# Two adjacency passes with counted ranks: an earlier first tile, a reordered end of the first pass, finer turns in the rank stage

**Profile.** One profiled execution on the slowest core, in us unless ns is written; L12 is line 12 of the kernel. 1 busy time (PEld: TensorE's weight loads), 2 busy tenths in 40 slices (PEclk: granted clock), 3 DMA queues, 4 the chain that ended last, 5 costly groups with the idle time before them and its releaser, 6 DMA issues.

```text
span 738.6 us, 20704 instructions
## 1 busy us (share of the span) xinstructions
PE 711.0 (96%) x8320; PEld 386.9 (52%) x8320; DVE 515.8 (70%) x468; ACT 369.8 (50%) x711; POOL 45.2 (6%) x58
## 2 busy tenths in 40 slices
PE   5899999999999999899999999999999999999996
PEld 2355565554555655565665655564444444455553
DVE  2999999999999999643546454565255255378784
ACT  1144444444444444577777777774124124377773
POOL 1111111111111011000000000000000000000000
PEclk9999999999999999999999999999999999999998
DMA  8799999999999999779999999999999999564601
GB/s 278 299 359 385 364 369 393 365 378 390 364 377 389 358 385 377 284 240 349 344 348 338 364 347 356 344 355 386 385 386 373 383 385 370 208 225 145 202 14 71
DMA packets 35366, 240.63 MB, mean 326 GB/s; under 512 B 3904, under 2 KB 4224, under 8 KB 14464
## 3 DMA queue, kind: packets, MB, share of 16 engines
q1 hardware_dynamic: 35328, 240.06, 86.7%
HBM read 225.63 MB, written 14.42 MB: 325 GB/s over the span
## 4 chain that ended last, share of the span: by engine, by line
PE 66%; DVE 19%; DMA 9%; issue 4%; ACT 1%; SPq 0%; DVEq 0%
PE psum L550 23%; PE psum L525 16%; DVE halves L800 13%; DMA adj<-adj_rows 8%; PE psum L591 7%; PE psum L427 6%; PE psum L595 6%; DVE halves L792 4%; PE psum L451 2%; PE psum L454 2%; PE psum L411 1%; PE psum L494 1%; DMA w_bytes<-x_cols 1%; PE psum L503 1%; DVE halves L863 1%
## 5 line engine op out<-in xcount | busy, mean ns | idle before, releaser
L427 PE MATMUL psum<-adj,e_now 128*64 128x512 f32 x800 | 222.6, 604 | 0.2 <-DMA adj<-adj_rows 0.2
L800 DVE TENSOR_TENSOR_SCAN halves<-halves 128x2560 bf16<-128x2560 bf16 x40 | 220.8, 5521 | 1.4
L550 PE MATMUL psum<-adj,t 128*64 128x256 f32 (+1 forms) x1280 | 211.2, 433 | 0.7 <-ACT hT L687 0.6
L653 ACT ACTIVATE w_bytes<-psum 128x512 f32 (+1 forms) x200 | 119.1, 597 | 169.6 <-PE psum L454 169.4
L451 PEld LDWEIGHTS psum<-minus_ident,halves 128*64 128x64 bf16 x1600 | 104.0, 111 | 80.7 <-issue 34.4
L451 PE MATMUL psum<-minus_ident,halves 128*64 128x128 bf16 x1600 | 123.1, 221 | 9.8 <-DVE halves L800 9.6
L454 PE MATMUL psum<-big_ident,halves 128*64 128x128 bf16 x1600 | 122.9, 221 | 0.0
L454 PEld LDWEIGHTS psum<-big_ident,halves 128*64 128x64 bf16 x1600 | 99.7, 111 | 43.2 <-issue 39.3
L871 DVE TENSOR_SCALAR halves<-adj 128x2560 bf16<-128x2560 f32 x40 | 59.6, 1493 | 89.3 <-DMA adj<-adj_cols 50.6
L550 PEld LDWEIGHTS psum<-adj,t 128*64 128x64 f32 x1280 | 83.0, 137 | 52.4 <-issue 46.1
L595 PE MATMUL psum<-halves,rank_w 128*64 128x256 bf16 x800 | 106.0, 273 | 0.0
(11 more groups left out here) (78 smaller groups left out, 407.9 us busy)
## 6 DMA issues: line engine op xcount, KB each, us to landing
adj<-adj_rows SPq DMA_DIRECT2D x80, 1280.0 KB, 8.3
adj<-adj_cols SPq DMA_DIRECT2D x80, 1280.0 KB, 8.1
adj<-w_spill SPq DMA_DIRECT2D x10, 1280.0 KB, 6.0
w_spill<-stage SPq DMA_DIRECT2D x20, 320.0 KB, 8.8
w_spill<-hi_mid SPq DMA_DIRECT2D x20, 320.0 KB, 8.6
w_bytes<-x_cols SPq DMA_DIRECT2D x2, 640.0 KB, 7.1
X<-x_rows SPq DMA_DIRECT2D x1, 1280.0 KB, 9.5
out_rows<-X SPq DMA_DIRECT2D x1, 1152.0 KB, 4.2
```

The lines of the kernel that those rows point to most:

```text
L427: last = nc.tensor.matmul(bank(c // 2)[low_row:low_row + D, :], e_now[:, i, :], adj[:, s, k * CHUNK:(k + 1) * CHUNK], start=first and i == ...
L550: last = nc.tensor.matmul(bank(H_BANK)[upper * D:(upper + 1) * D, c0:c1], t[:, UNIT * g + b, :], adj[:, g % RING, b * CHUNK + c0:b * CHUNK ...
L653: nc.scalar.activation(w_bytes[:, bass.ds(pair * (BLOCKS * P) + at * CHUNK, CHUNK)], bank(turn_bank(at)), ACT.Relu).then_inc(row_bytes, 1)
L800: nc.vector.tensor_tensor_scan(halves[:, 2 + half, :], halves[:, half, :], halves[:, half, :], before, ALU.add, ALU.max).then_inc(row_coun ...
```

**Old kernel.**

| what | value |
|---|---|
| time, median of 3 runs | 740.88 us (739.46 to 741.88) |
| the profiled execution: its time, its span | 740.35 us, 738.6 us |
| busy over the span: PE, DVE, ACT, POOL | 711.0, 515.8, 369.8, 45.2 us |
| DMA | 240.63 MB, mean 326 GB/s; 299 GB/s in the second of 40 slices |
| first pass, 60 to 290 us: PE, DVE, ACT busy, DMA share and rate | 225.31, 228.20, 98.51 of 230 us; 0.96, 375 GB/s |
| rank stage, 325 to 485 us: PE, DVE, ACT busy, DMA share and rate | 159.31, 78.92, 115.52 of 160 us; 0.99, 349 GB/s |
| f32 weight loads of `adj_times_t` (L550), mean of one | 137 ns |

**Task.**

```python
# layer 0 (W, diag, par differ for users and items)
e = par[0] * par[1] * (diag[:, None] * x @ W) + x
h = adj @ (adj.T @ e)
out = layernorm(h) * gamma + beta + x
x = layernorm(x + out)
# layer 1
mask = (adj != 0)
rank = cumsum(mask, axis=1)
deg = rank[:, -1:]
k = minimum(deg, 100)
pos = rank - (deg - k)
w = mask * where(pos > 0, 0.5 ** (k - pos), 0)
x = layernorm(x + w @ (x @ weight) + bias)
```

**Change tried.** Three things are done. The first adjacency tile is loaded ahead of all other inputs, and VectorE masks and counts it before the e work; for that w0 and xwT move to other buffers, and TensorE runs 16 matmuls on constants while the inputs load. In the last pair of the first pass the adjacency matmuls of the last two tiles come without turns between them, the turns of the first half follow, then the turning of t, and the turns of the second half come last; the copies to `t` go from VectorE to ScalarE, which makes them before it writes the last row bytes. In the rank stage each half of 256 columns is followed by one pair of f32 products of 128 columns; before, two halves were followed by one pair of 256 columns.

```diff
@@ -57,8 +57,9 @@
 
 
 LEFT, RIGHT, BOTH = (0, HALF), (HALF, CHUNK), (0, CHUNK)
-B_PRODUCTS = (((0, 0, LEFT), (1, 1, LEFT)), ((0, 0, RIGHT), (1, 1, RIGHT)), ((2, 0, LEFT), (3, 1, LEFT)),
-              ((2, 0, RIGHT), (3, 1, RIGHT)), ((4, 0, LEFT), (4, 1, RIGHT)))
+QUARTERS = tuple((q * P, (q + 1) * P) for q in range(CHUNK // P))
+B_PRODUCTS = tuple(((b, 0, q), (b + 1, 1, q)) for b in (0, 2) for q in QUARTERS)
+B_PRODUCTS += tuple(((4, 0, QUARTERS[q]), (4, 1, QUARTERS[q + 2])) for q in range(2))
 COLUMNS = ((0, D), (D, 2 * D))
 
 
@@ -115,6 +116,7 @@
 LAST_UNIT = finish(CHUNKS - 1) + 7
 E_STEPS0 = 2
 CONSTS = 14
+WARM = 16
 NORM_STEPS = 20
 LAST_STEPS = 8
 
@@ -160,8 +162,8 @@
         eps = sb("eps", [P, 1], F32)
 
         xT = w_bytes[0:D, 0:4 * N].bitcast(F32)
-        w0 = t[0:D, 0:2, :].rearrange("p two d -> p (two d)")
-        xwT = halves[:, 0:2, :].rearrange("p s c -> p (s c)").bitcast(F32)
+        w0 = low[0:D, 0:4, :].rearrange("p four d -> p (four d)").bitcast(F32)
+        xwT = t[:, :, :].rearrange("p b d -> p (b d)")
 
         more_stage = hi_mid[:, 0:PAIRS, :].rearrange("p b d -> p (b d)").bitcast(U8)
 
@@ -176,7 +178,6 @@
             return psum[:, b * CHUNK:(b + n) * CHUNK]
 
         H_BANK, TURN_BANK, Z_BANK = 5, 6, 7
-        T_BANKS = (5, 6, 7, 2, 3)
 
 
         def turn_bank(at):
@@ -267,22 +268,22 @@
 
         @block.sync
         def _(sp):
+            TILE = P * WIDE
+            rows_flat = adj_rows.rearrange("n p c -> (n p c)")
+            cols_flat = adj_cols.rearrange("j g p c -> (j g p c)")
+
+            def load_tile(source, at, s):
+                sp.dma_start(adj[:, s, :], source[bass.ds(at, TILE)].rearrange("(p c) -> p c", p=P))\
+                    .then_inc(adj_in[s], 16)
+
+            load_tile(rows_flat, 0, 0)
             sp.dma_start(w0, w_layer0).then_inc(w0_in, 16)
             for i in range(2):
                 half = slice(i * N // 2, (i + 1) * N // 2)
                 sp.dma_start(xT[:, half], x_cols[:, half]).then_inc(xT_in[i], 16)
             for dst, src in ((nodes[:, :], per_node), (pars[:, :], pars_rep), (X[:, :, :], x_rows)):
                 sp.dma_start(dst, src).then_inc(inputs_in, 16)
-
-            TILE = P * WIDE
-            rows_flat = adj_rows.rearrange("n p c -> (n p c)")
-            cols_flat = adj_cols.rearrange("j g p c -> (j g p c)")
-
-            def load_tile(source, at, s):
-                sp.dma_start(adj[:, s, :], source[bass.ds(at, TILE)].rearrange("(p c) -> p c", p=P))\
-                    .then_inc(adj_in[s], 16)
-
-            for s in range(RING):
+            for s in range(1, RING):
                 load_tile(rows_flat, s * TILE, s)
 
             for dst, src in ((reps[:, :, :], rows_rep), (w1[:, :], w_layer1)):
@@ -299,8 +300,10 @@
                         sp.wait_ge(row_masks, masked[s])
                     load_tile(rows_flat, at[s], s)
 
-            sp.wait_ge(row_masks, 2 * PAIRS)
             for g in range(RING):
+                if g < 2:
+
+                    sp.wait_ge(row_masks, 2 * PAIRS - 1 + g)
 
                 sp.wait_ge(tiles_used, A_TILES + g - RING + 1)
                 load_tile(cols_flat, g * TILE, g)
@@ -391,8 +394,13 @@
         @block.tensor
         def _(pe):
 
+            pe.wait_ge(consts_made, CONSTS)
+
+
+            for _ in range(WARM):
+                nc.tensor.matmul(bank(Z_BANK), minus_ident[:, :], shift[:, :].to_broadcast([P, CHUNK]),
+                                 start=True, stop=True)
             pe.wait_ge(w0_in, 16)
-            pe.wait_ge(consts_made, CONSTS)
             def turn_xw(k):
                 pe.wait_ge(xwT_copied, k + 1)
                 if k >= 3:
@@ -415,7 +423,7 @@
             turn_xw(CHUNKS // 2 - 1)
 
 
-            def tile_times_e(pair, s, first, final, turns, at_once=1):
+            def tile_times_e(pair, s, first, final, turns):
                 i, half = s // 2, s % 2
                 if half == 0:
 
@@ -431,9 +439,9 @@
                         last.then_inc(tiles_used, 1)
 
                     if c % 2:
-                        for turn in turns[:at_once]:
+                        for turn in turns[:1]:
                             turn_rows(*turn)
-                        del turns[:at_once]
+                        del turns[:1]
 
             def turn_rows(pair, at, first=False):
 
@@ -441,6 +449,9 @@
                 if n == 0:
 
                     pe.wait_ge(row_counts, 2 * pair + half + 1)
+                if first and at == 0:
+
+                    pe.wait_ge(e_step, E_STEPS0 + 3 * (CHUNKS // 2))
                 if not (first and at < 2):
 
                     pe.wait_ge(row_bytes, 2 * TURNS * pair + at - 1)
@@ -460,11 +471,9 @@
                 before = [] if first else [(pair - 1, TURNS + n) for n in range(TURNS)]
                 tile_times_e(pair, 0, first, final, before)
                 tile_times_e(pair, 1, first, final, before)
-                turns = [(pair, n, first) for n in range(TURNS)]
-                if final:
-                    turns += [(pair, TURNS + n) for n in range(TURNS)]
-                tile_times_e(pair, 2, first, final, turns, 2 if final else 1)
-                tile_times_e(pair, 3, first, final, turns, 3 if final else 1)
+                turns = [] if final else [(pair, n, first) for n in range(TURNS)]
+                tile_times_e(pair, 2, first, final, turns)
+                tile_times_e(pair, 3, first, final, turns)
 
             pair_a(0, True, False)
             with pe.Fori(1, PAIRS - 1) as pair:
@@ -472,16 +481,17 @@
             pair_a(PAIRS - 1, False, True)
 
 
+            for n in range(TURNS):
+                turn_rows(PAIRS - 1, n)
             for k in range(CHUNKS // 2):
 
                 pe.wait_ge(tT_copied, k + 1)
-                if k == 0:
-
-                    pe.wait_ge(row_bytes, 2 * TURNS * PAIRS)
                 for q in range(PER_CHUNK):
-                    last = nc.tensor.transpose(bank(T_BANKS[k])[:, q * P:(q + 1) * P],
+                    last = nc.tensor.transpose(bank(k)[:, q * P:(q + 1) * P],
                                                tT[:, k * CHUNK + q * P:k * CHUNK + (q + 1) * P], ident[:, :])
                 last.then_inc(t_turned, 1)
+            for n in range(TURNS):
+                turn_rows(PAIRS - 1, TURNS + n)
 
 
             def turn_h(s, first):
@@ -551,7 +561,7 @@
                         bank(H_BANK)[upper * D:(upper + 1) * D, c0:c1], t[:, UNIT * g + b, :],
                         adj[:, g % RING, b * CHUNK + c0:b * CHUNK + c1],
 
-                        start=g == 0 and b < 2 and c0 == 0, stop=g == UNITS - 1 and b >= 2, skip_group_check=True)
+                        start=g == 0 and (b == 0 or b == 1) and c0 == 0, stop=g == UNITS - 1 and b >= 2, skip_group_check=True)
                 return last
 
             def chunk_b(s, ranks, first=False, second=False):
@@ -568,8 +578,10 @@
                     if ranks:
                         pe.wait_ge(masks_made, s * UNITS + g + 1)
                     if first:
-
-                        pe.wait_ge(t_made, (UNIT * g + UNIT - 1) // PER_CHUNK + 1)
+                        if g == 0:
+
+                            pe.wait_ge(t_made, CHUNKS // 2)
+                            pe.wait_ge(row_bytes, 2 * TURNS * PAIRS)
                     for b in range(UNIT if ranks else 0):
                         for half in range(2):
 
@@ -596,11 +608,11 @@
                                                         halves[:, g % RING, at:at + HALF],
                                                         start=False, stop=True, skip_group_check=True)
                             last.then_inc(ranks_made, 1)
-                        if g == 0 and b == 0 and not first:
-
-                            pe.wait_ge(hT_copied, s)
-
-                        last = adj_times_t(g, B_PRODUCTS[b])
+                            if g == 0 and n == 0 and not first:
+
+                                pe.wait_ge(hT_copied, s)
+
+                            last = adj_times_t(g, B_PRODUCTS[2 * b + half])
                     if not ranks:
                         if g == 0:
 
@@ -657,11 +669,17 @@
             with act.Fori(1, PAIRS) as pair:
                 write_row_bytes(pair - 1, 1)
                 write_row_bytes(pair, 0)
-            write_row_bytes(PAIRS - 1, 1)
-
             act.wait_ge(tiles_used, A_TILES)
             for k in range(CHUNKS // 2):
                 nc.scalar.activation(tT[:, k * CHUNK:(k + 1) * CHUNK], bank(k), ACT.Copy).then_inc(tT_copied, 1)
+
+
+            for k in range(CHUNKS // 2):
+                act.wait_ge(t_turned, k + 1)
+                nc.scalar.activation(
+                    t[:, 2 * k * PER_CHUNK:(2 * k + 2) * PER_CHUNK, :].rearrange("p (h q) d -> p h q d", h=2),
+                    bank(k).rearrange("p (q h d) -> p h q d", q=PER_CHUNK, h=2), ACT.Copy).then_inc(t_made, 1)
+            write_row_bytes(PAIRS - 1, 1)
 
             def std(n, steps, of_step, made):
 
@@ -714,7 +732,6 @@
```

(53 more changed lines are left out.)

**Forecast.** VectorE was taken to pace the first pass, TensorE's blocks and ScalarE's queuing evacuations the rank stage. Three savings came off: 740.9 - 5.9 - 1.7 - 5 = 728.3, predicted as 728 us, range 720 to 737.

**Outcome.** The kernel now needs 0.56% more time.

The changed kernel takes 745.4 us (median of 20 runs, 739.06 to 751.6) against 740.39 us (738.81 to 742.18, 20 runs): ratio 1.0056, 95% interval [1.0041, 1.0071]. It is slower, and its times scatter over 12 us where those of before scatter over 3; four of the 20 (739.06 to 741.93 us) lie within the range of before. The ratio is that of the means without the longest run (751.6 us), which counts as slow; that of the medians is 1.0068. The profiled execution took 747.54 us, with a span of 745.8 us; what the stalls of the other executions were is not recorded.

What follows compares the result with a forecast made beforehand.

Steps and rivals of the forecast that it cites:

- Rank stage, 0.906 to 0.88 us a block, 5 us less: Rank stage, 200 blocks: f32 matmuls between halves stop ScalarE's two evacuations queuing; 0.906 to 0.88 us each, 5 us less.
- The strongest way to slower: f32 weight loads that show, 757 us: Rank stage: 30 ns showing in each of 4 passes per block adds 24 us, giving 757 us; slower overall given 0.11.
- First tile ahead of the e work, 5.9 us less at the last scan: First pass start: VectorE's first turn done while e inputs load, 7.0 less 1.1 us; last scan ends 5.9 us earlier.
- End of the pass, 1.7 us less: Last scan to first rank matmul, 9.25 us: adjacency matmuls, copies and turning of t move under the scan; 1.7 us off.

**Why the prediction was wrong.**

The main cause: in the rank stage TensorE ran out of instructions, 8.1 us of stalls in the profiled execution, with 4.4 us more for a halved clock behind them. The forecast was 728 us (720 to 737), the kernel takes 745.4 against 740.39, ratio 1.0056 [1.0041, 1.0071]. The new rank stage put alone into the kernel before took 745.4 us against 740.34; the change with the rank stage of before took 738.25 against 739.78. With TensorE's loop over the last three chunks of the stage written out, and the same matmuls in the same order, the change took 737.13 us, 0.9960 [0.9947, 0.9974] of the time before.

How it works here. Halving the f32 products to 128 columns doubles their number; a chunk executed in the loop has 1,376 recorded TensorE instructions, and 1,050 to 1,062 before. Instructions come in packets of 16,384 bytes, one for 256 instructions. Before, TensorE uses up 256 in 9.0 us; after the change in 6.9 us. In the first turn of TensorE's loop over chunks, which is the third chunk, the packets came too late for this: the third chunk took 50.00 us against 37.40, with stalls of 1.04, 3.07 and 4.01 us at the ends of 256-instruction blocks, each ending 1.4 to 1.5 us after a packet landed, and with the granted clock at 0.50 behind the two longer ones. In the turns after, a chunk took 36.95 us, and no packet came from 428.41 to 473.26 us. The number of instructions alone does not do it: with the smaller products left in the old order a chunk in the loop has as many (256 in 7.0 us), and its first turn lost 1.5 us against the next one, where the changed kernel lost 13.05.

Step by step:

- *Rank stage, 0.906 to 0.88 us a block, 5 us less.* The step that failed. The stage became 10.75 us longer in the profiled execution (197.54 against 186.79 us), by the waits for instructions and the half clock behind them. The direction was right for a block that runs: ten blocks from 440.00 to 448.89 us take 0.889 us each, near the forecast. Over whole chunks, later turns of the loop go from 37.40 to 36.95 us, 0.011 us a block, where 0.026 was forecast; that is 2.2 us over the stage. The sum counted only columns and evacuations. It did not count instructions, although the page of before showed a queue for them, with 31 packets.
- *The strongest way to slower: f32 weight loads that show, 757 us.* The wrong mechanism for a slower kernel. With 128-column products in the old order the kernel took 739.73 us against 739.78, and later turns 37.48 us a chunk against 37.40: twice as many f32 weight loads cost 0.08 us a chunk, so they are covered. This rival has its cost in each block; the cost was in one chunk of five.
- *First tile ahead of the e work, 5.9 us less at the last scan.* The mechanism was right, but the size hung on the clock: 3.7 us in the profiled execution. X, the last input of the e work, landed at 16.31 us, earlier than the 17.5 forecast, and the e work ended in time for a gain of 7 us. But TensorE had stood 1.70 us for the first copy of e, its clock was at 0.50 from 22.1 to 25.5 us, and its first turns came at 28.43 us; VectorE waited 3.37 us for them. The warm-up matmuls had ended 11.8 us before the adjacency work began, and did not prevent that here. With the loop written out, and the same start, the clock stayed at 1.00, VectorE waited 1.7 us, and the last scan ended 6.7 us earlier than before; but the rank stage then began only 0.8 us earlier than in the changed kernel.
- *End of the pass, 1.7 us less.* No gain: 9.81 us from the last scan to the first evacuation, 9.76 before, and 3.4 us of the 9.76 were at half clock. With the old end at full clock (the new rank stage put alone into the kernel before) it takes 8.40 us, so the new end is 1.4 us longer. The forecast had the copies of t.T under the scan; they began at 300.06 us, behind its end at 299.84. The copies to `t` moved from VectorE to ScalarE, which makes both kinds in a row (300.06 to 305.05 us) ahead of the last row bytes, and the turns of the last pair's first half came only behind ten adjacency matmuls (20 records), so that ScalarE stood 4.15 us before them.
- Both together, without the new rank stage: 1.6 us less by the ratio, where 7.6 were forecast.

Two explanations were tried and fell. That TensorE outruns the tile loads: the first two stalls lie between two matmuls with no wait between them, and masks waited 46.5 us for tiles in the rank stage, and 50.6 before. That the supply of instructions falls behind a little with each new chunk: with the second chunk as the first turn of the loop the stalls moved there (46.13 us), and with all chunks written out, where 256 instructions last 7.4 us, none came.

What stays open: what makes the packets late. With the ends of blocks counted from the stalls, the packets of the third chunk started 5.0 to 8.5 us after TensorE had begun the block at which it then was; where TensorE does not wait, a block lasts 6.7 to 8.0 us. When each tile load of the stage brought only half its columns it was 3.2 to 6.2 us (that chunk took 40.12 us, the kernel 737.85), with the smaller products in the old order 3.7 to 5.4, and with the loop written out, in the third to fifth chunk, 2.2 to 4.2. So data traffic plays a part; why the first turn of a loop and the new order do is not shown. The written-out chunks also have fewer instructions (1,297 against 1,376), and no run separates this from the loop itself.

The Trainium skill bears on this in "Runtime: NRT & Kernel Launch", section "Instruction fetch mechanics": refills come in blocks of 16 KiB, 256 instructions, TensorE's store holds 2,048, and prefetch is sequential. The trace agrees with the block (stalls 256 and 512 instructions apart, packets of 16,384 bytes) and fits the store (turns of 1,376 instructions behind the first bring at most one packet each); that prefetch is sequential no run here tests. The same section calls the cost of crossing a block boundary mostly hidden; here three boundaries cost 8.1 us, and the measurement decides.

**What to carry to other kernels.**

When a matmul is cut into smaller ones, count TensorE's instructions per microsecond as well as columns: here 256 in 9.0 us went unnoticed, 256 in 6.9 us stalled in the new order, with a DMA share of 0.92 between the first two stalls, and 256 in 7.0 us in the old order came within 16 instructions of it. So the count warns of a stall but does not decide it. Stalls marked "issue" between two matmuls with no wait between them, 256 instructions or a multiple of it apart, were missing instruction blocks here; compare such a stall with the packets of the instruction queue, and compare the first turn of a loop with its later ones and with the same code written out. A gain that is right for each block can be lost in the first turn of a loop.

**What the runs showed of the hardware that was not expected.**

- Instruction packets of 16,384 bytes each took about 1 us to move, and TensorE went on 1.2 to 1.6 us after one had landed, in every stall measured.
- With whole tiles and the new order the first turn of a loop took 46 to 50 us for a chunk that takes 36.95 us in later turns and 37.45 us written out. With the finer products in the old order it took 38.98 us against 37.48, and without the finer products the first turn cost nothing (37.40 against 37.39).
- Stalls of 3.07 and 4.01 us were followed by a granted clock of 0.50 for 3.4 and 6.8 us, and so were those of 2.8 and 2.4 us with the second chunk made the first turn of the loop (3.4 us each) and of 3.7 us with the new rank stage alone (6.8 us); stalls of 1.04 us, and of 1.4 us in the run with half tiles, were not.
- The same start of the kernel ran with the granted clock at 1.00 in one profiled run and at 0.50 for 3.4 us or more in four others; the last scan of the first pass ended at 296.81 us in the one and at 299.1 to 300.2 us in the four.
